# Experts' attention: 14 row-maximum jobs made ahead in the projection stage, and half of the stack copies on ScalarE's DMA queue

## The chip, the cores and the metric

The kernel runs on one core of a Trainium2 chip. The core has TensorE (matmuls), VectorE, ScalarE, GpSimd, and SyncE, which here only issues DMAs. The metric is the device time of one execution in microseconds; lower is better.

## What is computed

The reference is a small language-model tower over 2048 tokens. Two layers of embedding, banded attention and mixture of experts come first; the last block has four experts, and each runs over all 2048 tokens (x is 2048 x 128, the expert's width is 256, 16 heads of 16). What matters here is the attention inside each expert:

```python
qkv = h @ aiw + aib                    # h: 2048 x 256
q, k, v = heads(...)                   # 16 heads of 16
attn = softmax(einsum('bhqd,bhkd->bhqk', q, k) * SCALE)   # full, 2048 x 2048 per head
o = einsum('bhqk,bhkd->bhqd', attn, v)
h = o @ aow + aob
```

After the attention each expert's output feeds two LSTMs, one in each direction, over the 2048 positions.

## The kernel before, in words

`layer1_experts` calls `expert_front` in a hardware loop over the four experts, then `lstms` once for all, then `expert_back` per expert. `expert_front` goes through `project_heads` and `full_attention`, each a block in which the five engines have their own instruction streams, joined by semaphores. A block ends when all its streams have ended.

The query and key values are held as pairs of half-precision numbers, a high and a low part. `project_heads` computes them with TensorE, ScalarE writes the high part (line 1085) and VectorE the low part (line 1095), and SP then copies the strips of each head into two stacks, `g_qs` and `g_ks` (lines 1041 and 1043): six DMAs of 64 KB for each of 16 heads. Eight heads depend on the first half of the projections (m = 0), eight on the second (m = 1). A pair of heads shares one column of a stack.

The attention of a head group (4 heads, g) and a block of 512 queries (b) is a unit; there are 16 units, four blocks for each of four groups. In a unit 16 key tiles are gone through. For each tile TensorE makes four scores (line 1137, one per head, 128 keys x 512 queries), ScalarE the four exponentials (line 1188), TensorE the four products with the values (line 1159), which sum up in bank 3. Scores use banks 0 to 2.

The softmax needs each query's maximum before the exponential. `Highest` finds it ahead of time: `multiply(unit, m)` (line 977) makes scores of 128 queries against 512 keys for two heads into two of banks 4 to 7, `reduce(unit, m)` (line 984) takes their maxima on VectorE. There are 32 such jobs for a unit (`PAIR_JOBS`). After the 32nd, `negate` (lines 989 to 992) makes one small tile of negated maxima, and `place` (line 1005) copies it with 16 DMAs on SP's queue into a row of `g_qs`, where the score matmul adds it as the 49th row. `scores` for the first tile of a unit waits for these copies (`c.placed`).

Unit 0's 32 jobs are made in `project_heads`, beside the value projections. The other 15 units' jobs are made in `full_attention`: four at its start, then two per key tile, so TensorE's job stream is four jobs ahead. A job waits until the reduction two jobs earlier is done. When all units' jobs are made, `maximum()` does nothing.

The order of TensorE's stream in a tile k is written out by hand: a job, scores 0 and 1, a job, score 2, the values of tile k - 1, score 3. ScalarE follows the scores, and after the first tile of a unit copies bank 3 of the unit before to SBUF (line 1182). VectorE makes the reductions only. `project_heads` ends once SP has seen the first maxima placed and all stacks filled.

Of the kernel before, what the change touches and what calls it, by code (L numbers as in the profile page):

```python
# [738 lines left out]
KT = W // P  # L739
# [5 lines left out]
PAIR_JOBS = 2 * 4 * BLKS  # L745
ROW_SCALE = 2.0 ** 15
PROB_SLOTS = 12
GATES = 4 * W
MT = GATES // P
UNITS = KT * EXPERTS  # L750
PRODUCT = 2.0 ** 11
HALVES = 2
ROWS = 2 * EXPERTS
QUARTER = GATES // 4
COLS = QUARTER // HALVES
# [252 lines left out]
def project_heads(c, hT, win, bin_, bqk, oT, qs, ks, v4, highest):  # L1008


    nc = c.nc
    sides = [(s, m) for m in range(KT) for s in range(2)]
    heads_per = P // HD
    split = oT[:, :, :].bitcast(F16).rearrange("p g (x t) -> p (g x) t", t=T)
    with ExitStack() as mem:
        scale = c.sb(mem, "p_row_scale", [P, P], F16)

        def high(s, m):
            return split[:, 2 * s + m, :]

        def low(s, m):
            return split[:, 4 + 2 * s + m, :]

        def strip(h):
            return slice(HD * (h % heads_per), HD * (h % heads_per) + HD)

        def stack_part(stack, h, n):
            at = 64 * (h % 2) + HD * n
            return stack[at:at + HD, h // 2, :]

        with nc.Block() as block:
            @block.sync
            def _(sp):
                sp.wait_ge(c.vectored, 1)
                for row in (STACK, 64 + STACK):
                    sp.dma_start(ks[row:row + 1, :, :].rearrange("o p (x n) -> o (p x) n", n=P), scale[:, :]).then_inc(c.loaded, 16)
                for m in range(KT):
                    sp.wait_ge(c.evacuated, 8 * (m + 1))
                    for h in range(m * heads_per, (m + 1) * heads_per):
                        for n, part in enumerate((high, high, low)):  # L1040
                            sp.dma_start(stack_part(qs, h, n), part(0, m)[strip(h), :]).then_inc(c.stacked[h // 2], 16)
                        for n, part in enumerate((high, low, high)):
                            sp.dma_start(stack_part(ks, h, n), part(1, m)[strip(h), :]).then_inc(c.stacked[h // 2], 16)
                sp.wait_ge(c.turned, 1)
                highest.place(sp, 0)
                sp.wait_ge(c.placed[0], 16 * highest.PLACES)
                for p in range(HEAD_PAIRS):
                    sp.wait_ge(c.stacked[p], 16 * 12)
                sp.wait_ge(c.loaded, 32)

            @block.gpsimd
            def _(pool):
                nc.gpsimd.memset(v4[:, :, :, HD + 1:32], 0.0)
                nc.gpsimd.memset(v4[:, :, :, HD:HD + 1], 1.0)

            @block.tensor
            def _(pe):
                for j in range(4 * len(sides)):
                    (s, m), b = sides[j // 4], j % 4
                    if j >= 4:  # L1060
                        pe.wait_ge(c.evacuated, j - 3)
                    for k in range(KT):
                        last = nc.tensor.matmul(c.psum[:, j % 4, :], win[:, k, s * W + m * P:s * W + (m + 1) * P],
                                                hT[:, k, b * BLK:(b + 1) * BLK], start=(k == 0), stop=(k == KT - 1))
                    last.then_inc(c.multiplied, 1)
                for i in range(TILES):
                    j = 4 * len(sides) + i
                    pe.wait_ge(c.evacuated, j - 3)
                    for k in range(KT):
                        last = nc.tensor.matmul(c.psum[:, j % 4, 0:W], hT[:, k, i * P:(i + 1) * P], win[:, k, 2 * W:3 * W],  # L1070
                                                start=(k == 0), stop=(k == KT - 1))
                    last.then_inc(c.multiplied, 1)
                    for n in (2 * i, 2 * i + 1):
                        if n % 16 == 0:
                            pe.wait_ge(c.stacked[n // 16], 16 * 12)
                        if n >= 2:
                            pe.wait_ge(c.reduced, n - 1)
                        highest.multiply(0, n).then_inc(c.scored, 1)

            @block.scalar  # L1080
            def _(act):
                for j in range(4 * len(sides)):
                    (s, m), b = sides[j // 4], j % 4
                    act.wait_ge(c.multiplied, j + 1)
                    nc.scalar.activation(high(s, m)[:, b * BLK:(b + 1) * BLK], c.psum[:, j % 4, :], ACT.Identity,
                                         bias=bqk[:, s * KT + m:s * KT + m + 1]).then_inc(c.activated, 1)

            @block.vector
            def _(dve):
                nc.vector.memset(scale[:, :], ROW_SCALE).then_inc(c.vectored, 1)  # L1090
                nc.vector.memset(highest.rows16[:, :, GH * 4:], 0.0)
                for j in range(4 * len(sides)):
                    (s, m), b = sides[j // 4], j % 4
                    dve.wait_ge(c.activated, j + 1)
                    nc.vector.scalar_tensor_tensor(out=low(s, m)[:, b * BLK:(b + 1) * BLK], in0=c.psum[:, j % 4, :],
                                                   scalar=bqk[:, s * KT + m:s * KT + m + 1],
                                                   in1=high(s, m)[:, b * BLK:(b + 1) * BLK], op0=ALU.add,
                                                   op1=ALU.subtract).then_inc(c.evacuated, 1)
                for i in range(TILES):
                    j = 4 * len(sides) + i  # L1100
                    dve.wait_ge(c.multiplied, j + 1)
                    nc.vector.tensor_tensor(v4[:, i, :, 0:HD], c.psum[:, j % 4, 0:W].rearrange("p (h d) -> p h d", d=HD),
                                            bin_[:, 2 * W:3 * W].rearrange("p (h d) -> p h d", d=HD), ALU.add).then_inc(c.evacuated, 1)
                    for n in (2 * i, 2 * i + 1):
                        dve.wait_ge(c.scored, n + 1)
                        highest.reduce(0, n).then_inc(c.reduced, 1)
                dve.wait_ge(c.reduced, PAIR_JOBS)
                highest.negate(Chain(dve, c.stepped), 0).then_inc(c.turned, 1)
        c.clear()


def full_attention(c, qs, ks, v4, oT, highest):
# [5 lines left out]
    with ExitStack() as mem:  # L1118
        probs = c.sb(mem, "t_probs", [P, PROB_SLOTS, BLK])

        with nc.Block() as block:
            @block.tensor
            def _(pe):
                made = [PAIR_JOBS]

                def scores(n):

# [12 lines left out]
                def maximum():  # L1140

                    unit, m = divmod(made[0], PAIR_JOBS)
                    if unit == BLOCKS:
                        return
                    done = made[0] - PAIR_JOBS
                    if done >= 2:
                        pe.wait_ge(c.reduced, done - 1)
                    highest.multiply(unit, m).then_inc(c.scored, 1)
                    made[0] += 1

                def values(k):
# [6 lines left out]
                    for h in range(GH):  # L1158
                        last = nc.tensor.matmul(c.psum[32 * h:32 * h + 32, OUT, :], v4[:, t, GH * g + h, :],  # L1159
                                                probs[:, (GH * k + h) % PROB_SLOTS, :], start=(t == 0), stop=(t == TILES - 1))  # L1160
                    last.then_inc(c.valued, 1)

                for n in range(4):
                    maximum()
                for k in range(BLOCKS * TILES):
                    maximum()
                    scores(GH * k)
# [9 lines left out]
            def _(act):  # L1177
# [6 lines left out]
                for n in range(BLOCKS * CHUNKS):  # L1184
                    act.wait_ge(c.multiplied, n + 1)
                    if n >= PROB_SLOTS:
                        act.wait_ge(c.valued, (n - PROB_SLOTS) // GH + 1)
# [6 lines left out]
            @block.vector  # L1194
            def _(dve):
                step = Chain(dve, c.stepped)
                for unit in range(1, BLOCKS):
                    for m in range(PAIR_JOBS):
                        n = (unit - 1) * PAIR_JOBS + m
                        dve.wait_ge(c.scored, n + 1)  # L1200
                        highest.reduce(unit, m).then_inc(c.reduced, 1)
                    dve.wait_ge(c.reduced, unit * PAIR_JOBS)
                    highest.negate(step, unit).then_inc(c.turned, 1)

            @block.sync
# [419 lines left out]
```

## Time and profile before

| | |
|---|---|
| median of three runs | 15935.44 us (15932.95 to 15941.2) |
| the profiled execution | 15934.39 us |
| its span | 15932.8 us |
| TensorE busy, share of the span | 13553.1 us, 85% |
| VectorE busy | 10394.7 us, 65% |
| ScalarE busy | 5780.0 us, 36% |
| mean granted TensorE clock | 0.939 |

The span covers all stages one after the other, so the shares are averages over stages with different limits; the expert fronts lie between 1.6 and 6.3 ms, the LSTMs behind them. In the rows below "PE" is TensorE's matmuls, "PEld" its weight loads, "DVE" VectorE, "ACT" ScalarE, "POOL" GpSimd, "SPq" DMAs issued by SyncE. The granted clock is 1.00 at 2.4 GHz and 0.50 at 1.2 GHz. "L1137" is line 1137. In a timeline row the columns are start (us), length (us), engine, line, operation, out<-in, shapes, count, and in brackets the engine's idle time before it with what released it. Rows with a count above one run several instructions together.

### The profile page before, as it was taken

How to read it: one execution, taken by the hardware profiler on the slowest of the kernel's cores; microseconds unless marked ns; L12 is line 12 of the kernel's file. 1: busy time of each engine (PE TensorE's matmuls, PEld its weight loads, DVE VectorE, ACT ScalarE, POOL GpSimd, SP SyncE). 2: the span in 40 equal slices, each digit the busy share in tenths (PEclk: the TensorE clock that was granted, in tenths of full speed). 3: DMA queues.
4: the chain of work that ended last, by engine and by line, in shares of the span. 5: the costliest groups of instructions: out<-in, count | busy, mean ns of one | idle time of the engine just before them, and what ended most of it. 6: DMA issues, size and time to landing. Idle time of an engine off the chain costs nothing. (4 is left out here: it accounts for less than half of the span.)

```text
span 15932.8 us, 1234531 instructions
## 1 busy us (share of the span) xinstructions
PE 13553.1 (85%) x551472; PEld 9597.8 (60%) x551472; DVE 10394.7 (65%) x42306; ACT 5780.0 (36%) x21940; POOL 943.3 (6%) x4275
## 2 busy tenths in 40 slices
PE   6999588688787786999999999999999999999965
PEld 5656212212212212888888888888888888888832
DVE  4885684674774773666666666666666666666622
ACT  3224374363462561333333333333333333333321
POOL 0000000000000000001010100101010100101000
PEclk8999788888888887999999999999999999999988
DMA  0000101101101002000000000000000000000000
GB/s 5 17 18 1 22 1 38 36 1 54 20 1 57 17 1 78 7 9 11 9 11 9 11 9 7 11 9 11 9 11 9 11 8 8 11 9 11 7 33 35
DMA packets 226457, 254.38 MB, mean 16 GB/s; under 512 B 35920, under 2 KB 202304, under 8 KB 217920
## 3 DMA queue, kind: packets, MB, share of 16 engines
q1 hardware_dynamic: 219424, 232.13, 5.3%
q0 software_dynamic: 6688, 17.84, 0.4%
q8 instruction: 194, 3.18, 0.1%
q14 instruction: 151, 1.24, 0.0%
HBM read 138.16 MB, written 84.97 MB: 14 GB/s over the span
## 5 line engine op out<-in xcount | busy, mean ns | idle before, releaser
L1358 PE MATMUL banks<-l_wh,l_state 128*16 128x128 f16 x524288 | 8047.3, 219 | 828.3 <-DVE l_state L1430 641.5
L1358 PEld LDWEIGHTS banks<-l_wh,l_state 128*16 128x16 f16 x524288 | 7369.1, 90 | 1506.6 <-DVE l_state L1430 780.4
L984 DVE TENSOR_REDUCE r_best<-banks 128x2 f32<-128x1024 f32 x2048 | 2406.8, 1218 | 607.7 <-PE banks L977 584.3
L1379 ACT ACTIVATE l_gates<-l_z 128x24 f32<-128x24 f32 x4096 | 912.2, 223 | 4916.0 <-DVE l_z L1415 4897.9
L1188 ACT ACTIVATE t_probs<-banks 128x512 f32<-128x512 f32 x4096 | 2129.0, 603 | 957.5 <-PE banks L1137 956.6
L1137 PE MATMUL banks<-g_qs,g_ks 49*128 49x512 f16 x4096 | 1330.4, 421 | 428.6 <-DMA g_qs<-r_turned 392.6
L1413 DVE STREAM_TRANSPOSE l_turned<-banks 128x128 f32<-128x128 f32 x4096 | 1295.4, 316 | 286.8 <-PE banks L1358 180.6
L1418 DVE TENSOR_TENSOR l_kept<-l_gates,l_cell 128x8 f32<-128x8 f32 x4096 | 685.3, 167 | 1196.5 <-ACT l_gates L1379 1196.5
L1137 PEld LDWEIGHTS banks<-g_qs,g_ks 49*128 49x128 f16 x4096 | 316.8, 97 | 1889.4 <-ACT t_probs L1188 1243.2
L1426 DVE TENSOR_TENSOR l_state<-l_opened,l_squashed 128x8 f16<-128x8 f32 x4096 | 808.2, 197 | 826.6 <-ACT l_squashed L1387 825.7
L1444 POOL COPY l_past<-l_h 128x8 f32 x4096 | 809.2, 198 | 8003.0 <-DVE l_state L1430 8002.6
L1387 ACT ACTIVATE l_squashed<-l_cell 128x8 f32<-128x8 f32 x4096 | 855.2, 209 | 1092.4 <-DVE l_cell L1422 1092.4
L1159 PE MATMUL banks<-t_probs,g_v 128*32 128x512 f32 x8192 | 1235.7, 679 | 3.0 <-ACT t_probs L1188 2.7
L977 PE MATMUL banks<-g_ks,g_qs 48*128 48x512 f16 x4096 | 1068.8, 410 | 153.6 <-PEq L71 81.0
L1383 ACT ACTIVATE banks<-l_xin 128x128 f32 x4096 | 1069.2, 261 | 0.0
L1423 DVE TENSOR_SCALAR l_opened<-l_gates,l_held 128x8 f32<-128x8 f32 x4096 | 923.8, 226 | 0.0
L1430 DVE TENSOR_TENSOR l_state<-l_h,l_state 128x8 f16<-128x8 f32 x4096 | 803.5, 196 | 142.0
L1415 DVE TENSOR_TENSOR l_z<-l_turned 128x32 f32<-128x32 f32 x4096 | 786.8, 192 | 139.7
L1381 ACT ACTIVATE l_gates<-l_z 128x8 f32<-128x8 f32 x4096 | 788.1, 192 | 0.0
L1422 DVE TENSOR_TENSOR l_cell<-l_kept,l_fresh 128x8 f32<-128x8 f32 x4096 | 682.7, 167 | 139.5
L1420 DVE TENSOR_TENSOR l_fresh<-l_gates 128x8 f32<-128x8 f32 x4096 | 685.4, 167 | 0.0
L1428 DVE TENSOR_TENSOR l_h<-l_opened,l_squashed 128x8 f32<-128x8 f32 x4096 | 656.9, 160 | 0.0
(262 smaller groups left out, 7933.0 us busy)
## 6 DMA issues: line engine op xcount, KB each, us to landing
projections<-p_stage SPq DMA_DIRECT2D x128, 512.0 KB, 3.2
l_xin<-projections SPq DMA_DIRECT2D x1024, 64.0 KB
g_qs<-r_turned SPq DMA_DIRECT2D x1024, 0.2 KB
hidden_states<-l_past POOLq DMA_DIRECT2D x128, 128.0 KB, 3.3
b_past<-hidden_states SPq DMA_DIRECT2D x16, 1024.0 KB
m_weights<-in_L_ffn_w SPq DMA_DIRECT2D x192, 64.0 KB, 1.9
g_qs<-f_oT SPq DMA_DIRECT2D x192, 64.0 KB, 2.3
g_ks<-f_oT SPq DMA_DIRECT2D x192, 64.0 KB, 2.4
```

Source lines behind the costliest of these rows:

```text
L977: last = c.nc.tensor.matmul(c.psum[:, 4 + 2 * (m % 2) + hh, :], self.qs[at:at + STACK, p, b * BLK + i * P:b * BLK + (i + 1) * P], self.ks[ ...
L984: return c.nc.vector.tensor_reduce(self.best[:, unit % 2, 2 * m:2 * m + 2], c.psum[:, 4 + 2 * (m % 2):6 + 2 * (m % 2), :], AX, ALU.max)
L1137: nc.tensor.matmul(c.psum[:, n % 3, :], ks[row:row + STACK + 1, p, t * P:(t + 1) * P], qs[row:row + STACK + 1, p, b * BLK:(b + 1) * BLK], ...
L1159: last = nc.tensor.matmul(c.psum[32 * h:32 * h + 32, OUT, :], v4[:, t, GH * g + h, :], probs[:, (GH * k + h) % PROB_SLOTS, :], start=(t == ...
L1188: nc.scalar.activation(probs[:, n % PROB_SLOTS, :], c.psum[:, n % 3, :], ACT.Exp, scale=float(HD) ** -0.5).then_inc(c.exponents, 1)
L1358: last = nc.tensor.matmul(c.psum[32 * j:32 * j + ROWS * HALVES, d, 0:COLS], state[:, d, at:at + ROWS * HALVES], wh[:, part, d, e, k, first ...
L1379: nc.scalar.activation(gates[:, d, 0:3 * UNITS], z[:, d, 0:3 * UNITS], ACT.Sigmoid, scale=1 / PRODUCT).then_inc(sems["gated"][d], 1)
L1383: nc.scalar.activation(c.psum[:, d, 0:COLS], xin[:, d, q, bass.ds(at, 1), :].rearrange("p a c -> p (a c)"), ACT.Copy, scale=PRODUCT).then_ ...
L1387: nc.scalar.activation(squashed[:, d, :], cell[:, d, :], ACT.Tanh).then_inc(sems["squashed"][d], 1)
L1413: nc.vector.transpose(turned[:, d, :], c.psum[:, d, 0:COLS]).then_inc(dve_step[d], 1)
L1423: nc.vector.tensor_scalar(opened[:, d, :], gate(d, 2), held[:, :], None, ALU.mult).then_inc(dve_step[d], 1)
L1444: nc.gpsimd.tensor_copy(past[:, d, q, :, bass.ds(at, 1)].rearrange("p n a -> p (n a)"), h[:, d, :]).then_inc(sems["kept"][d], 1)
```

## The change

A constant `LEAD = 14` is added. `project_heads` makes the first 14 jobs of unit 1 behind unit 0's 32, on TensorE and on VectorE (there behind the negation of unit 0). `full_attention` no longer makes four jobs at its start; its counters and waits are shifted by `LEAD`. The stack copies are put into a function `stack_heads(queue, m)`; the heads of m = 0 stay on SP's queue, those of m = 1 are issued by ScalarE behind its last activation of the stage. The number of jobs, scores, values and DMAs is unchanged.

```diff
+LEAD = 14
@@ project_heads
+        def stack_heads(queue, m):
+
+            queue.wait_ge(c.evacuated, 8 * (m + 1))
+            for h in range(m * heads_per, (m + 1) * heads_per):
+                for n, part in enumerate((high, high, low)):
+                    queue.dma_start(stack_part(qs, h, n), part(0, m)[strip(h), :]).then_inc(c.stacked[h // 2], 16)
+                for n, part in enumerate((high, low, high)):
+                    queue.dma_start(stack_part(ks, h, n), part(1, m)[strip(h), :]).then_inc(c.stacked[h // 2], 16)
+
@@ sync
-                for m in range(KT):
-                    sp.wait_ge(c.evacuated, 8 * (m + 1))
-                    for h in range(m * heads_per, (m + 1) * heads_per):
...
+                stack_heads(sp, 0)
                 sp.wait_ge(c.turned, 1)
                 highest.place(sp, 0)
@@ tensor
+                for n in range(LEAD):
+                    pe.wait_ge(c.reduced, PAIR_JOBS + n - 1)
+                    highest.multiply(1, n).then_inc(c.scored, 1)
@@ scalar
+                stack_heads(act, 1)
@@ vector
                 highest.negate(Chain(dve, c.stepped), 0).then_inc(c.turned, 1)
+                for n in range(LEAD):
+                    dve.wait_ge(c.scored, PAIR_JOBS + n + 1)
+                    highest.reduce(1, n).then_inc(c.reduced, 1)
@@ full_attention, tensor
-                made = [PAIR_JOBS]
+                made = [PAIR_JOBS + LEAD]
...
-                    done = made[0] - PAIR_JOBS
+                    done = made[0] - PAIR_JOBS - LEAD
...
-                for n in range(4):
-                    maximum()
                 for k in range(BLOCKS * TILES):
                     maximum()
                     scores(GH * k)
@@ full_attention, vector
-                    for m in range(PAIR_JOBS):
-                        n = (unit - 1) * PAIR_JOBS + m
+                    for m in range(LEAD if unit == 1 else 0, PAIR_JOBS):
+                        n = (unit - 1) * PAIR_JOBS + m - LEAD
...
-                    dve.wait_ge(c.reduced, unit * PAIR_JOBS)
+                    dve.wait_ge(c.reduced, unit * PAIR_JOBS - LEAD)
```

## Rows read from the trace of the kernel before

**Rows 1.** Busy time by stretch: seam, first and fourth attention, most of the LSTMs.

```profile
core 0: us, PE busy (x) PEld busy (x) DVE busy (x) ACT busy (x) POOL busy (x), PEclk, DMA share, GB/s
1849.00:1866.70 17.70, 0.00 (x0) 0.00 (x0) 0.49 (x3) 0.00 (x0) 0.00 (x0) 0.50 0.24 41
1866.70:2648.10 781.40, 665.11 (x4032) 144.18 (x4032) 572.19 (x525) 539.75 (x1041) 0.00 (x0) 0.86 0.00 1
...
5297.00:6078.40 781.40, 664.87 (x4032) 144.14 (x4032) 572.19 (x525) 539.69 (x1041) 0.00 (x0) 0.86 0.00 1
6300.00:15200.00 8900.00, 8037.13 (x523616) 7359.63 (x523620) 6168.40 (x36815) 2855.64 (x16363) 900.13 (x4213) 1.00 0.03 9
```

**Rows 2.** Waits, first attention stage: who waited for whom, total, times, longest.

```profile
PE banks L1137 <- DMA g_qs<-r_turned: 98.2, 15, 7.0
```

**Rows 3.** Timeline, end of unit 0 in the first expert.

```profile
1907.60 5.77 DVE L984 TENSOR_REDUCE r_best<-banks 128x2 f32<-128x1024 f32 x5
1907.70 9.83 SPq L1005 DMA_DIRECT2D g_qs<-r_turned  x16
...
1911.50 0.39 PE L1137 MATMUL banks<-g_qs,g_ks 49*128 49x512 f16 x1
...
1918.58 0.61 PE L1137 MATMUL banks<-g_qs,g_ks 49*128 49x512 f16 x2 [6.47 <-DMA g_qs<-r_turned]
```

**Rows 4.** Timeline, key tiles in the middle of unit 14.

```profile
2545.67 28.65 DVE L984 TENSOR_REDUCE r_best<-banks 128x2 f32<-128x1024 f32 x24 [0.76 <-PE banks L977]
...
2558.06 0.39 PE L1137 MATMUL banks<-g_qs,g_ks 49*128 49x512 f16 x1
...
2559.79 2.06 ACT L1188 ACTIVATE t_probs<-banks 128x512 f32<-128x512 f32 x4 [0.33 <-PE banks L1137]
...
2560.45 0.39 PE L1137 MATMUL banks<-g_qs,g_ks 49*128 49x512 f16 x1
```

**Rows 5.** Timeline, end of the projection stage and start of the attention stage.

```profile
1849.34 0.21 DVE L992 STREAM_TRANSPOSE r_turned<-r_rows 128x32 f16<-128x32 f16 x1
...
1854.76 62.77 SPq L1005 DMA_DIRECT2D g_qs<-r_turned  x32
1866.75 1.28 ACT L1188 ACT_TABLE_LOAD   x1 [60.94 <-PEq L71]
...
1867.43 9.14 DVE L984 TENSOR_REDUCE r_best<-banks 128x2 f32<-128x1024 f32 x8 [17.88 <-PE banks L977]
...
1871.38 0.63 PE L1137 MATMUL banks<-g_qs,g_ks 49*128 49x512 f16 x2
...
1882.46 0.39 PE L1137 MATMUL banks<-g_qs,g_ks 49*128 49x512 f16 x1
```

**Rows 6.** One line's instructions, duration min/median/max in ns, first and last start.

```profile
L1041 SPq DMA_DIRECT2D g_qs<-f_oT x48: 507/590/1400, 1792.9 to 1852.2; - x48
```

**Rows 7.** Timeline, last tiles of unit 14, and unit 15 to its copy.

```profile
2576.10 0.60 PE L1137 MATMUL banks<-g_qs,g_ks 49*128 49x512 f16 x3
...
2578.49 0.39 PE L1137 MATMUL banks<-g_qs,g_ks 49*128 49x512 f16 x1
...
2618.33 1.03 PE L1137 MATMUL banks<-g_qs,g_ks 49*128 49x512 f16 x3
...
2622.02 1.03 PE L1137 MATMUL banks<-g_qs,g_ks 49*128 49x512 f16 x3
...
2644.18 0.60 PE L1137 MATMUL banks<-g_qs,g_ks 49*128 49x512 f16 x1
...
2647.48 0.60 ACT L1182 ACTIVATE f_oT<-banks 128x512 f32<-128x512 f32 x1 [2.06 <-PE banks L1159]
```

**Rows 8.** Busy time by stretch: unit 0; two tiles without maxima; last unit; projection loop.

```profile
1880.00:1907.00 27.00, 26.76 (x185) 6.33 (x181) 26.54 (x24) 22.93 (x45) 0.00 (x0) 1.00 0.00 1
...
2573.70:2578.50 4.80, 3.85 (x29) 0.89 (x25) 1.23 (x4) 4.15 (x9) 0.00 (x0) 1.00 0.00 0
2582.50:2647.40 64.90, 56.87 (x200) 7.06 (x200) 0.00 (x0) 33.63 (x65) 0.00 (x0) 0.50 0.00 1
...
1819.00:1848.00 29.00, 19.37 (x85) 8.90 (x84) 29.00 (x35) 0.00 (x0) 0.00 (x0) 1.00 0.62 103
```

More of the change, by code:

```diff
@@ L1036, in _ @@
                     sp.dma_start(ks[row:row + 1, :, :].rearrange("o p (x n) -> o (p x) n", n=P), scale[:, :]).then_inc(c.loaded, 16)
-                for m in range(KT):
-                    sp.wait_ge(c.evacuated, 8 * (m + 1))
-                    for h in range(m * heads_per, (m + 1) * heads_per):
[L1040 to L1043, printed above, removed]
+                stack_heads(sp, 0)
                 sp.wait_ge(c.turned, 1)
```

## The prediction

> **What bounds the kernel now.** I read the table of stages first. The LSTM stage takes 8.9 of the 15.9 ms and the change does not touch it; four attention stages of 781.4 us each come before it, one per expert, and the change lies in them and in the 17.7 us of near-silence ahead of each [rows 1]. Inside a stage I read the waits: TensorE stood still for 98.2 us in 15 pieces for the same DMAs, the small copies of the row maxima into `g_qs` [rows 2]. So the question is how these 15 stalls arise and what sets the pace between them.
>
> The timeline of a unit's end [rows 3] shows the stall. VectorE negates the maxima of unit 1 and goes on with the first jobs of unit 2 at 1907.60; SP issues the 16 copies from 1907.70, 9.83 us long; the last score of unit 0 starts at 1911.50, and the first score of unit 1 only at 1918.58, 1.05 us behind the last issue (1907.70 + 9.83 = 1917.53). From the last maximum to placed rows it is thus 0.6 + 9.83 + 1.05 = 11.5 us. With 4 jobs ahead and two per key tile, job 32 of a unit is issued in tile 13 of 16, so only two tiles cover these 11.5 us: 11.5 - 2 x 2.39 = 6.7 us stay open, and the row shows 6.47.
>
> Between the stalls a tile takes 2.39 us [rows 4], from one third score to the next (2558.06 to 2560.45). In it the third score waits for an exponential, the values matmuls follow it, the fourth score follows these, and its exponential frees the next third score: a loop of TensorE and ScalarE. VectorE runs beside it at 28.65 / 24 = 1.194 us per reduction, two per tile, so it has hardly any air there. At two other places it does one in 9.14 / 8 = 1.143 us [rows 5] and one in 5.77 / 5 = 1.154 us [rows 3], so its floor is about 2.3 us per tile, just below the loop.
>
> The last unit has no maxima left, yet its tiles take 2622.02 - 2618.33 = 3.69 us [rows 7], because TensorE is at its lower level, 1.2 GHz (granted clock 0.50), for the whole of it; two tiles earlier, also without maxima, a tile took 2578.49 - 2576.10 = 2.39 us at 1.00, 2.4 GHz [rows 7, 8]. The clock fell in the stall between them.
>
> **Part by part, one expert.** Times are those of the first expert; the fourth has the same length to 0.1 us and the same busy times [rows 1].
>
> *Stack copies.* SP issues 96 at a median 0.59 us, from 1792.9 until the maxima copies start at 1854.76, though VectorE had turned the maxima at 1849.55 [rows 5, 6]. With 48 of them on ScalarE's queue, SP is free by about 1824 and starts the 16 copies at 1849.6. ScalarE has nothing else to do from 1805.8 to the next stage (the table load at 1866.75 stands behind 60.94 us of idleness [rows 5]). No row has a DMA issue on ScalarE. The nearest is SP's 0.59 us: 48 x 0.62 us, with the gaps between them, end at 1836. Up to 59 / 48 = 1.2 us each would cost nothing, so I take zero; only beyond that would the stage end later. One queue made a DMA share of 0.62 [rows 8], so two together would want about 1.2 and stretch the 17 us in which both run to some 21. Nobody waits for the late pairs; TensorE's maxima need pairs 0 and 1 only, both on SP.
>
> *Fourteen jobs in the projection stage.* They fill VectorE's idle time behind 1849.55. Behind the wait on `scored` nothing but these jobs is queued; behind TensorE's waits on `reduced` nothing at all. Cost: 14 x 1.143 = 16.0 us, to 1865.6. SP with its copies is done at 1849.6 + 9.83 + 1.05 = 1860.5, so VectorE now ends the stage. Before, SP ended it: 1854.76 + 9.83 + 1.05 = 1865.6. The two are equal, so the attention stage starts at 1866.7 as before: **0 us**. Bounds: at 1.194 each it ends 0.7 us later; a stage cannot end before 1860.5, so at most 5 us sooner if fewer us per job were needed. I take 0. In this sum the second queue alone buys nothing: VectorE hides it.
>
> *The four jobs at the head of the attention stage.* The first score starts at 1871.38, 4.6 us into the stage; now it can start after one job, about 0.4 us in, and its exponential waits for the table load to end at 1.28 us: **-4.0 us**. The slow start at 1.2 GHz stays as it was (fourth score of tile 3 at 1882.46 [rows 5]).
>
> *The fourteen regular unit ends.* From the fourth score of unit 0's last tile (1911.50 [rows 3]) to that of unit 14 (2578.49 [rows 7]) it is 666.99 / 14 = 47.64 us per unit. With 14 jobs ahead job 32 goes out in tile 8; seven tiles, 16.7 us, cover the 11.5 us with some 5 us to spare, so no stall and no fall of the clock. What is late next is the loop itself: 16 x 2.39 = 38.24 us. To it I add VectorE's negation: 0.6 us in its queue, of which the loop felt 0.37 (1882.46 + 12 x 2.39 = 1911.14 against 1911.50), and ScalarE's copy of the finished unit, 0.59 us in a tile with 0.33 us of air (0.33 is 2.39 less four exponentials in 2.06 [rows 4]): about 0.28. That is 38.9 us per unit. Bounds: nothing for both (38.24), or all of both (39.4). Gain 47.64 - 38.9 = 8.75, x 14 = **-122.5 us**.
>
> *The last unit.* Now 65.69 us (2578.49 to 2644.18), its stall and sixteen tiles of about 3.69. After: 16 x 2.39 + 0.28 = 38.5, if the clock stays up: **-27.2 us**. The tail behind the last score takes 2647.48 + 0.59 - 2644.18 = 3.9 us at 1.2 GHz; I put 2.6 at 2.4 GHz: **-1.3 us**.
>
> Sum: 4.0 + 122.5 + 27.2 + 1.3 = 155.0 us per expert, 620 for four. The profiled execution took 15934.4 us (span 15932.8), the median of the runs is 1 us above it: 15935.4 - 620 = **15315 us**.
>
> **Will the clock stay up without the maxima?** They run out seven tiles before the last unit, so 23 tiles go without them. For: in the projection loop TensorE was busy 19.37 of 29 us and kept 1.00, and in the two tiles without maxima it was busy 3.85 of 4.80 us at 1.00 [rows 8]. Against: in the last unit 56.87 busy of 64.90 us, stall included, did not lift it from 0.50 [rows 8]. The one speaks of keeping the clock, the other of regaining it, and after the change it need only be kept.
> The Trainium skill (TensorE: Matmul & The Clock Gate, Part 1) says that the engine is slow by default, that sustained activity releases it and idleness takes it back. By it the last unit, busy for most of its time, should have risen, and a drop after the change would be regained at little cost to the sum; that unit's rows do not agree, so I price a drop as lasting.
>
> **Rivals.**
> *A, the clock drops in the tail (0.20).* Then 16 to 23 tiles cost 1.30 us more each, and 1.3 at the end: 22 to 31 us per expert, 88 to 125 in all: 15403 to 15440 us.
> *B, the stall stays (0.03).* That needs the rows to be placed more than 5 us later than the present 11.5 us, or the lead to be eaten at the unit ends. Against it: each unit makes and uses 32 jobs. Only the head is gained then, 16 us: about 15920.
> *C, slower (0.03).* TensorE settles at 1.2 GHz for the attention stage, as in the present last unit, since no stall and refill lies at the unit ends any more. Tiles of 3.69 us make 256 x 3.69 + 6 = 951 us in place of 781: 170 more per expert, 16615 us in all. It decides from 155 / 1.30 = 119 slow tiles of 256 on. Against: with maxima TensorE went up from 0.50 after each stall, and held 1.00 over the 27 us shown of unit 0 [rows 8].
> *D, VectorE becomes the pace (inside the forecast's own range).* If 1.194 us is its floor, a unit costs 39.1 and not 38.9: 13 us in all.
>
> **Numbers.** Forecast 0.74, A 0.20, B 0.03, C 0.03. The forecast's own range is 15315 less 36 (negation and copy free) to 15315 plus 28 (both in full). With A's upper end and some us for the stage seam: 15270 to 15445. Faster by over 0.2% (32 us, about what a measurement can tell): 0.94 (forecast and A) and half of B, 0.95; within 0.2% 0.02; slower 0.03.
>
> **What the profile after will show.** Right: no wait of TensorE for `g_qs<-r_turned` at unit ends; `placed` copies done two tiles ahead of use; reductions from 1849.6 to 1865.6 in the projection stage and the attention stage starting near 1866.7; fourth scores 38.9 us apart by unit; tiles of 2.39 us at granted clock 1.00 in the last unit; a stage of about 626 us in place of 781. Wrong: a last unit at 0.50 (A); a unit period over 39.5 (an unseen wait in the loop); ScalarE's 48 issues ending behind 1866 (its issue is dearer than 1.2 us, and the stage starts later); a stage seam later than 1868.

## The result and the profile after

| | before | after |
|---|---|---|
| median | 15938.32 us (4 runs beside it) | 15362.43 us (15360.74 to 15365.55, 4 runs) |
| ratio | | 0.9637, 95% interval 0.962 to 0.9654 |
| profiled execution | 15934.39 us, span 15932.8 | 15360.74 us, span 15359.1 |
| mean granted clock | 0.939 | 0.959 |

The kernel is 3.6% faster. The forecast was 15315 us with a range of 15270 to 15445: the time lies 47 us above the forecast. The two spans differ by 573.7 us where the sum had 620.

Waits of the first attention stage after, the four longest. This is the view of [rows 2], and its row is gone: nobody waits for `g_qs<-r_turned` any more.

```profile
PEld banks L1148 <- ACT t_probs L1197: 324.4, 513, 1.7
ACT t_probs L1197 <- PE banks L1148: 102.4, 240, 1.6
PEld banks L978 <- DVE r_best L985: 81.3, 216, 0.9
ACT L1197 <- PEq L71: 60.4, 1, 60.4
```

ScalarE copies each finished unit once (line 1191 after), so these copies mark the units. The timeline of the first expert around its last units, then that of the second:

```profile
2392.70 0.59 ACT L1191 ACTIVATE f_oT<-banks 128x512 f32<-128x512 f32 x1
2431.57 0.59 ACT L1191 ACTIVATE f_oT<-banks 128x512 f32<-128x512 f32 x1
2470.07 0.59 ACT L1191 ACTIVATE f_oT<-banks 128x512 f32<-128x512 f32 x1
2526.53 0.60 ACT L1191 ACTIVATE f_oT<-banks 128x512 f32<-128x512 f32 x1 [2.06 <-PE banks L1170]
...
3476.62 0.59 ACT L1191 ACTIVATE f_oT<-banks 128x512 f32<-128x512 f32 x1
3514.02 0.60 ACT L1191 ACTIVATE f_oT<-banks 128x512 f32<-128x512 f32 x1 [1.19 <-PE banks L1170]
```

A unit takes 2431.57 - 2392.70 = 38.87 us, and this figure (38.86 or 38.87) stands thirteen times in a row in each of the four experts, where it was 47.64 on average. The next one takes 38.50: the negation in it is the last one, and VectorE has no jobs behind it. The last takes 56.46 in the first expert and 37.40 in the second. The stretches of the whole stages and of these last units show why; their columns are those of [rows 1]:

```profile
1883.10:2527.20 644.10, 621.57 (x4004) 140.07 (x4004) 554.65 (x511) 538.10 (x1041) 0.00 (x0) 0.95 0.01 1
2889.50:3514.60 625.10, 599.94 (x4004) 140.16 (x4004) 554.60 (x511) 538.08 (x1041) 0.00 (x0) 0.99 0.01 1
2473.20:2526.50 53.30, 49.16 (x174) 6.04 (x173) 0.00 (x0) 28.54 (x56) 0.00 (x0) 0.50 0.00 0
3476.60:3514.00 37.40, 29.84 (x186) 6.67 (x186) 0.00 (x0) 31.59 (x62) 0.00 (x0) 1.00 0.00 1
```

Two stages take 644 us and two 625, where all took 781.4 [rows 1]. The whole difference of 19 us is the clock of the last unit, 0.50 in the first and third expert, 1.00 in the second and fourth. In the first expert TensorE waits for the copy of the finished sum in the last unit's first tile, and the tile behind it is slow:

```profile
2470.80 1.06 PE L1170 MATMUL banks<-t_probs,g_v 128*32 128x512 f32 x8 [0.19 <-ACT f_oT L1191]
2471.80 0.77 PE L1148 MATMUL banks<-g_qs,g_ks 49*128 49x512 f16 x3
2472.88 0.55 PE L1148 MATMUL banks<-g_qs,g_ks 49*128 49x512 f16 x1 [0.31 <-ACT t_probs L1197]
2473.35 1.94 PE L1170 MATMUL banks<-t_probs,g_v 128*32 128x512 f32 x8
```

The seam ahead of the second expert's attention (VectorE's last negation, its fourteen reductions, SP's copies, the first item of the attention stage):

```profile
2860.32 1.89 ACTq L1039 DMA_DIRECT2D g_ks<-f_oT  x3
...
2872.19 0.22 DVE L990 TENSOR_REDUCE r_neg<-r_best 128x16 f32<-128x64 f32 x1
...
2872.79 15.89 DVE L985 TENSOR_REDUCE r_best<-banks 128x2 f32<-128x1024 f32 x14
...
2872.89 9.93 SPq L1006 DMA_DIRECT2D g_qs<-r_turned  x16
...
2889.58 1.28 ACT L1197 ACT_TABLE_LOAD   x1 [59.71 <-PEq L71]
```

VectorE ends at 2888.68, SP at 2882.82, so VectorE's jobs end the stage, as forecast. ScalarE issues three copies in 1.89 us, 0.63 each, and is done at 2862.2, long before. From the negation to the attention stage it is 17.39 us; before it was 18.55 in the same expert:

```profile
2991.81 0.22 DVE L989 TENSOR_REDUCE r_neg<-r_best 128x16 f32<-128x64 f32 x1
...
3010.36 1.28 ACT L1188 ACT_TABLE_LOAD   x1 [60.86 <-PEq L71]
```

This is the largest difference of the four. In the other experts the stretch was 17.9 us before, and it is 17.3 after, so the change shortens it by 0.7 us on average.

One part of the missing 47 us lies outside the change. The first expert's attention starts at 1883.2, not at 1866.8. The 16 us arise in the attention of the second layer, whose code is the same; its ScalarE stream begins and ends with these table loads (first pair before, second pair after):

```profile
1179.41 1.28 ACT L412 ACT_TABLE_LOAD   x1 [20.11 <-PEq L71]
...
1587.09 1.28 ACT L176 ACT_TABLE_LOAD   x1 [10.87 <-PEq L721]
```

```profile
1180.23 1.28 ACT L412 ACT_TABLE_LOAD   x1 [20.04 <-PEq L71]
...
1604.22 1.28 ACT L176 ACT_TABLE_LOAD   x1 [10.72 <-PEq L721]
```

That is 407.7 us before and 424.0 after. The granted clock of the 55 us behind the first load is 0.91 before and 0.59 after (the same stretch of either profile, before first):

```profile
1180.00:1235.00 55.00, 47.05 (x250) 30.71 (x251) 30.08 (x62) 24.15 (x58) 0.00 (x0) 0.91 0.00 1
```

```profile
1180.00:1235.00 55.00, 51.77 (x195) 37.93 (x195) 22.82 (x50) 20.44 (x49) 0.00 (x0) 0.59 0.00 1
```

The profiles of the eleven experiments below show the same stretch with three lengths, 408 us in two of them, 411 to 412 in five, 424 in four, in kernels of all kinds. It is not a property of the change. The same holds, in small, for the projections ahead of the negation, whose code is also the same: from the stage's first table load (line 176) to the negation it takes between 128.2 and 132.1 us, with one queue as with two, and the longer times go with a lower granted clock.

### The profile page after: what moved, and what is told of

Read it like the earlier page. It is cut to its first block and busy times, and to the rows that moved or that the text cites. A ratio compares the mean times of both kernels' runs of the same rounds, so it can differ in the third digit from the quotient of the medians.

```text
span 15359.1 us, 1234531 instructions
## 1 busy us (share of the span) xinstructions
PE 13390.0 (87%) x551472; PEld 9604.6 (63%) x551472; DVE 10389.7 (68%) x42306; ACT 5778.6 (38%) x21940; POOL 943.3 (6%) x4275
## 3 DMA queue, kind: packets, MB, share of 16 engines
q10 hardware_dynamic: 6144, 12.60, 0.5%
## 5 line engine op out<-in xcount | busy, mean ns | idle before, releaser
L1148 PE MATMUL banks<-g_qs,g_ks 49*128 49x512 f16 x4096 | 1241.7, 390 | 55.7 <-ACT t_probs L1197 37.4
L1170 PE MATMUL banks<-t_probs,g_v 128*32 128x512 f32 x8192 | 1120.5, 619 | 14.2 <-ACT f_oT L1191 11.5
L978 PE MATMUL banks<-g_ks,g_qs 48*128 48x512 f16 x4096 | 1010.3, 393 | 109.8 <-DVE r_best L985 98.9
```

What stands on the lines that cost most here:

```text
L978: last = c.nc.tensor.matmul(c.psum[:, 4 + 2 * (m % 2) + hh, :], self.qs[at:at + STACK, p, b * BLK + i * P:b * BLK + (i + 1) * P], self.ks[ ...
L1148: nc.tensor.matmul(c.psum[:, n % 3, :], ks[row:row + STACK + 1, p, t * P:(t + 1) * P], qs[row:row + STACK + 1, p, b * BLK:(b + 1) * BLK], ...
```

## The experiments

The theory is that the gain is the stall at 60 unit ends and the clock lost in it; the seam is set by whichever of VectorE and SP ends last; the last units are a matter of whether TensorE keeps its clock. Its rivals are that the second queue is what pays, or that the last units fall for another reason. In each line below the time is the median of all its runs, beside the median of the kernel before in its group.

**Each part alone.** First the jobs without the queue:

```diff
                 stack_heads(sp, 0)
+                stack_heads(sp, 1)
...
-                stack_heads(act, 1)
```

> The fourteen jobs in the projection stage and the counters as in the changed kernel, but all 96 stack copies on SP's queue. Theory: the second queue buys nothing, since VectorE's 14 reductions (16.0 us) end the stage at the same moment as SP's copies would (both 16 us behind the end of unit 0's maxima): the time of the changed kernel, 15362 us, give or take the clock of the last units (19 us for each one that falls to 1.2 GHz; two of four fell in the changed kernel). Rival: the second queue is what brings the stage's end forward, by 5 us per expert: 15382 us and attention stages that start 5 us later behind the last VectorE reduction of unit 0.

Measured: 15316.65 us (15304.57 to 15327.66) against 15931.94, ratio 0.9615 (0.9599 to 0.9631). In its profile all four last units hold 1.00 and the four attention stages take 625 to 626 us. That, with 412 us for the second layer's attention, is why its time lies below that of the changed kernel. The seam of its second expert:

```profile
2846.18 0.22 DVE L990 TENSOR_REDUCE r_neg<-r_best 128x16 f32<-128x64 f32 x1
...
2852.65 9.92 SPq L1006 DMA_DIRECT2D g_qs<-r_turned  x16
...
2864.55 1.28 ACT L1197 ACT_TABLE_LOAD   x1 [60.68 <-PEq L71]
```

It is 18.37 us against 17.39 with both queues. SP issues its last copy by 2862.57 and VectorE ends at 2862.66. The attention stage follows 1.9 us behind VectorE, where it followed 0.9 us behind in the changed kernel, so it is SP's copies, which still have to land, that end the stage here. Over the four experts the stretch is 18.1 to 18.9 us against 17.3 to 17.4. So beside fourteen jobs the second queue is worth 1.0 us per expert, neither zero nor the rival's 5. All of the large gain is the jobs.

Then the queue without the jobs: `stack_heads` as in the change, four jobs at the attention's head as before.

> The kernel before with half of the stack copies on ScalarE's queue, nothing else. Theory: SP starts the 16 copies of the first maxima 5.1 us sooner, nothing else is late there, so each stage seam is 5 us shorter: 20 us in all, 15918 us, and the stall of 6.5 us at each unit end stays. Rival: ScalarE's 48 issues or the shared DMA engines end later than SP's and take the place, no gain, 15938 us.

Measured: 15920.76 us (15901.41 to 15928.36, 10 runs) against 15931.94, ratio 0.9992 (0.9982 to 1.0002): a gain of 11 us in the medians that the interval doesn't part from none. Its profile shows the seam clearly (second expert):

```profile
3011.16 0.22 DVE L989 TENSOR_REDUCE r_neg<-r_best 128x16 f32<-128x64 f32 x1
...
3011.86 9.93 SPq L1005 DMA_DIRECT2D g_qs<-r_turned  x16
...
3023.76 1.28 ACT L1192 ACT_TABLE_LOAD   x1 [55.66 <-PEq L71]
```

12.60 us in place of 18.55; over the four experts 12.6 to 12.7 in place of 17.9 to 18.5, 5.4 us each on average and 22 us in all. Against that the two profiles show stretches that have nothing to do with the queue: the second layer's attention took 424 us here and 408 before, the four projections up to the negation took 10 us more together, and one last unit of four rose to 1.00 and took about 20 us less. So the 5.4 us are seen in the stage, and the total does not show them apart from this scatter. The stall stays, as expected.

**The head of the stage.** The changed kernel with `LEAD = 4`: against the queue alone, only four jobs have moved.

> The changed kernel with 4 jobs ahead, made in the projection stage. Against the queue-only kernel (15921 us) just four jobs have changed their place. Theory: the stage seam is SP's, as there, and the head of the attention stage is 4.0 us shorter: 16 us less, 15905 us; the unit ends keep their stall of 6.5 us and their 47.7 us. Rival: the earlier start meets the table load and the slow clock and gives nothing back: 15921 us.

Measured: 15897.18 us (15888.38 to 15908.5, 10 runs) against 15927.31, ratio 0.9981 (0.9972 to 0.9991). Between the groups that is 0.0011 below the queue alone, 17 us, with intervals that overlap. By the profile the fourth score of tile 3 in the second expert comes 10.9 us behind the stage's table load (3017.48 against 3006.54), where it was 1882.46 - 1866.75 = 15.7 in the first expert before [rows 5] and in the second as well: 4.8 us per expert.

**How many jobs.** `LEAD = 10`:

> The changed kernel with 10 jobs ahead in place of 14. Theory: the rows are placed 11.6 us behind the last maximum, five tiles (12.0 us) cover that, so no stall; the stage seam is 4 x 1.14 = 4.6 us shorter per expert, 18 us in all: 15344 us, give or take 19 us for each last unit whose clock falls or holds in another way. Rival: the cover is short, TensorE waits again for the copies, 0.5 to 2.4 us at each of 60 unit ends, 30 to 140 us, and 15370 to 15490 us.

Measured: 15291.82 us (15288.97 to 15295.26) against 15931.94, ratio 0.960 (0.9584 to 0.9616). No wait for the copies, every regular unit 38.87 us again, four stages of 625.1 us, none of the last units slow. This seam is 12.80 us (VectorE's negation to the table load):

```profile
2835.14 0.22 DVE L990 TENSOR_REDUCE r_neg<-r_best 128x16 f32<-128x64 f32 x1
...
2835.73 11.36 DVE L985 TENSOR_REDUCE r_best<-banks 128x2 f32<-128x1024 f32 x10
...
2835.84 9.93 SPq L1006 DMA_DIRECT2D g_qs<-r_turned  x16
...
2847.94 1.28 ACT L1197 ACT_TABLE_LOAD   x1 [55.87 <-PEq L71]
```

4.6 us less than with fourteen, to the tenth. Ten jobs are enough, and the four more only lengthen the seam. Fewer would hardly shorten it further: the kernel with no jobs here and both queues had 12.6 us, set by SP. It has the lowest median of all kernels here.

The same with all copies on SP's queue:

> Ten jobs ahead, but all stack copies on SP's queue. Theory: with ten jobs VectorE ends 11.4 us behind the negation and no longer hides SP; SP with 96 copies ends the stage 5.6 us later than with 48, from the last negation to the attention stage 18.4 in place of 12.8 us, so 4 x 5.6 = 22 us more than ten jobs with both queues: 15314 us. Rival: the second queue is worth nothing here either, 15292 us.

Measured: 15314.79 us (15312.26 to 15341.67) against 15927.31, ratio 0.9622 (0.9606 to 0.9638). Its seam is 17.77 us (2850.85 to 2868.62), 5.0 more than with both queues, here and as the mean of four, somewhat less than the 5.6 expected. So the second queue pays as soon as VectorE no longer hides SP. The medians alone do not show this: they differ by 23 us, where the four seams make 20 us and the unchanged second layer (423.5 against 407.7 us in the profiles) would make another 16.

`LEAD = 8`:

> 8 jobs ahead. Theory: job 32 of a unit goes out in tile 11, four tiles, 9.6 us, cover 11.6 us and more with the second of the two jobs' place in the tile, so a stall of 1 to 2 us comes back at each of 60 unit ends: 60 to 120 us more than with ten, 15350 to 15410 us, if the clock survives so short a pause. Rival: the pause also costs the clock at each end, 5 to 9 us per unit as before: 15600 us and more.

Measured: 15520.67 us (15516.39 to 15524.67) against 15932.4, ratio 0.9742 (0.9726 to 0.9759): 229 us more than with ten, between both expectations. The wait for the copies is back, 33.4 us in 15 pieces on the weight loads of the first expert, and it costs more than itself. Waits, then the timeline at one unit end, then stretches just before the pause, behind it, and in the last unit:

```profile
PEld banks L1148 <- DMA g_qs<-r_turned: 33.4, 15, 2.5
```

```profile
2074.40 0.39 PE L1148 MATMUL banks<-g_qs,g_ks 49*128 49x512 f16 x2 [1.67 <-DMA g_qs<-r_turned]
```

```profile
2069.00:2072.00 3.00, 2.98 (x24) 0.56 (x16) 2.97 (x4) 2.67 (x6) 0.00 (x0) 1.00 0.01 0
2074.40:2080.00 5.60, 5.60 (x33) 1.27 (x34) 3.58 (x3) 4.13 (x8) 0.00 (x0) 0.70 0.02 4
2500.00:2552.00 52.00, 47.89 (x173) 5.83 (x165) 0.00 (x0) 27.51 (x54) 0.00 (x0) 0.50 0.00 0
```

Here the clock fell behind a pause of 1.67 us. It did so at 45 of the 60 unit ends of the four experts; at the other 15 it held. A regular unit takes about 41.8 us here, 2.9 more than 38.87, and the last unit of three experts runs at 0.50 to its end (57.61 from copy to copy; 37.40 in the other). The expectation of 60 to 120 us had the clock survive; at most unit ends it did not.

**The clock of the last unit.** The changed kernel once more, unchanged:

> The changed kernel once more, on the chip of this group. Theory: its median of 15362 us holds about 38 us for two last units of four in which the clock fell and 16 us for an unchanged stretch ahead of the experts in which it also fell; where a clock falls hangs on when the stretch begins, so on another chip or in another execution the time may be anywhere from 15305 (no fall) to 15380 us. Rival: these falls belong to the kernel, 15362 within 5 us again, and lead only on SP's queue is truly faster by 45 us.

Measured: 15334.49 us (15319.07 to 15356.95) against 15932.4, ratio 0.9626 (0.961 to 0.9642): 28 us below the first group of runs, with a spread of 38 us. In its profile one of four last units falls, in the third expert. Here are its matmuls at that place:

```profile
4440.37 1.07 PE L1170 MATMUL banks<-t_probs,g_v 128*32 128x512 f32 x8 [0.19 <-ACT f_oT L1191]
4441.37 0.77 PE L1148 MATMUL banks<-g_qs,g_ks 49*128 49x512 f16 x3
4442.44 0.48 PE L1148 MATMUL banks<-g_qs,g_ks 49*128 49x512 f16 x1 [0.31 <-ACT t_probs L1197]
4442.85 1.93 PE L1170 MATMUL banks<-t_probs,g_v 128*32 128x512 f32 x8
```

This is the place at which both falls of the first profile began: three falls, each right behind the wait for the copy in the last unit's first tile, 589.8 to 589.9 us behind the start of its stage; the slow values matmuls come 2.5 us behind that wait. The last units that hold have the same wait, so it alone does not decide. So the 19 us per fall do not belong to the kernel as such, and part of the 47 us above the forecast is chance.

What sets the falls apart is where the granted clock stands at the stage's start. Each attention stage begins at 0.50 and rises some microseconds later. Over its first 10 us the mean granted clock is 0.69 in the three experts whose last unit fell. Here are the first and second expert of the first profile, of which the first fell:

```profile
1883.16:1893.16 10.00, 9.86 (x51) 2.35 (x55) 8.00 (x7) 8.06 (x15) 0.00 (x0) 0.69 0.01 2
2889.58:2899.58 10.00, 9.91 (x51) 2.33 (x55) 7.78 (x7) 7.93 (x15) 0.00 (x0) 0.67 0.01 2
```

In the 17 other last units without filler that entered at 1.00 and held (the changed kernel twice, the jobs alone, both kernels with ten jobs) the same figure is 0.56 to 0.67 or 0.70 to 0.73, and never 0.69. So whether a last unit falls goes with the moment at which its stage begins, not with its code.

Filler in all tiles without maxima, in the changed kernel (`made[0]` goes on counting; the matmuls repeat unit 15's and nobody reads them):

```diff
-                    if unit == BLOCKS:
+                    if unit >= BLOCKS:
+                        pe.wait_ge(c.reduced, min(made[0], BLOCKS * PAIR_JOBS + 1) - PAIR_JOBS - LEAD - 1)
+                        highest.multiply(BLOCKS - 1, m)
+                        made[0] += 1
                         return
```

> The changed kernel in which TensorE goes on with two jobs per tile when all maxima are made: they repeat matmuls of unit 15 into the job banks, nobody reads them, and the output stays that of the reference. Theory: in the changed kernel the clock fell in the last unit of two of four experts (19 us each) because a tile without maxima at the unit's change leaves TensorE too little to do; with the filler all four last units take 38.5 us at 1.00: 38 us less, 15324 us. Rival one: the clock falls for another reason (a long full-speed stretch before it): no gain, 15362 us. Rival two: the filler matmuls lengthen the tile above 2.39 us: later than 15324 by 92 tiles times the excess.

Measured: 15316.85 us (15306.77 to 15322.9) against 15931.94, ratio 0.9616 (0.960 to 0.9632). All four last units hold 1.00; the first one:

```profile
2455.00:2492.00 37.00, 35.62 (x245) 8.32 (x242) 0.00 (x0) 31.75 (x62) 0.00 (x0) 1.00 0.00 1
```

It is 35.62 of 37 us busy where the second expert after had 29.84 of 37.40, with the same 37.40 from copy to copy: the filler costs nothing. The unit before the last takes 38.50 us with filler too, so it is not TensorE's missing jobs that make it shorter than 38.87. Two of these four stages (the third and fourth expert) began like those that fell, and held; this is the third:

```profile
3846.41:3856.41 10.00, 9.85 (x51) 2.35 (x55) 7.96 (x7) 8.03 (x15) 0.00 (x0) 0.69 0.01 2
```

Filler only in the last two tiles of unit 14 and the first two of unit 15:

> The changed kernel with filler only in the two tiles on either side of the change to the last unit (eight jobs, nobody reads them). Theory: the clock falls only where a tile without maxima meets the wait for the copy of the finished sum, so these eight jobs are enough to hold the clock in all four last units: units of 38 us, and no stretch at 0.50 in them. Rival: any tile without maxima can lose the clock, so the falls move elsewhere into the last unit and one or two of four still show 0.50.

Measured: 15318.31 us (15304.42 to 15327.99) against 15932.4, ratio 0.9613 (0.9597 to 0.9629). Again no fall in four, and again two stages (the second and third expert) began at 0.69. This is the second:

```profile
2874.18:2884.18 10.00, 9.86 (x51) 2.35 (x55) 7.96 (x7) 8.02 (x15) 0.00 (x0) 0.69 0.01 2
```

And with ten jobs:

> Ten jobs ahead and the filler matmuls in all tiles without maxima (nobody reads them, the output stays that of the reference). Theory: each of the four last units holds 1.00 whatever the start, so the time is that of ten jobs alone where no last unit falls, 15292 us, and its runs lie closer together. Rival: the filler costs by itself, more than 10 us on top of 15292.

Measured: 15304.88 us (15289.42 to 15307.79) against 15927.31, ratio 0.9608 (0.9592 to 0.9625). All four hold, but they held with ten jobs without filler too; its runs do not lie closer together, and the 13 us above that kernel go with the unchanged stretch of 423.5 us in this profile.

Taken together: of 20 last units entered at 1.00 without filler (the changed kernel twice, the jobs alone, both kernels with ten jobs) three fell; of twelve with filler none. With a chance of 3 in 20 each, twelve would hold by luck 14% of the time (0.85 to the twelfth). The comparison is sharper among the seven stages that began at 0.69, all with fourteen jobs: the three without filler fell, the four with filler held. If the filler did nothing, only one in 35 ways of placing three falls among seven would look like this. That makes it likely that the filler prevents the falls. It is not proof, as the cases are few and the 0.69 was found afterwards.

What it does in the other direction is shown by the kernel before with the same filler:

> The kernel before with filler matmuls in the tiles that have no maxima (they repeat matmuls of unit 15, nobody reads them, the output stays that of the reference). Theory: the last unit starts at 1.2 GHz behind its stall and stays there because such tiles leave TensorE idle between scores; with two jobs per tile it is busy throughout and rises, as at the other 14 unit ends: the last unit takes about 47 in place of 66 us, 4 x 18 = 72 us less than the kernel before. Rival: the clock stays down for the last unit for another reason: the tiles get longer with the filler, 0.8 us each, 4 x 16 x 0.8 = 50 us more.

Measured: 15867.7 us (15853.47 to 15873.13, 5 runs) against 15932.4, ratio 0.9961 (0.9947 to 0.9975): 65 us less. The last unit enters at 0.50 behind its stall, with slow matmuls as in [rows 7], and then rises; timeline, and a stretch of it:

```profile
2590.43 0.61 PE L1137 MATMUL banks<-g_qs,g_ks 49*128 49x512 f16 x2 [6.82 <-DMA g_qs<-r_turned]
...
2591.82 1.93 PE L1163 MATMUL banks<-t_probs,g_v 128*32 128x512 f32 x8
...
2598.67 1.06 PE L1163 MATMUL banks<-t_probs,g_v 128*32 128x512 f32 x8
```

```profile
2595.00:2632.00 37.00, 35.82 (x241) 8.37 (x242) 0.00 (x0) 31.38 (x61) 0.00 (x0) 0.97 0.00 1
```

From the second-to-last copy to the last it is 38.12 us (2594.82 to 2632.94), where the kernel before took 57.6. All four experts do so. So more work on TensorE made the last unit shorter by 19.5 us, four times. Without filler it rose in one of four experts of the queue-only kernel and in one of four with eight jobs ahead, and in none of the kernel before or of the one with four jobs ahead. The four units make 78 us; the medians show 65, and the profile, of the fastest of the five runs, 81.

## Why the prediction held, and where it did not

*The stall.* Right: 11.5 us from the last maximum to placed rows, two tiles of cover before, seven after. Its waits are gone.

*The fourteen regular units.* Right to the tenth: 38.87 us against 38.9. Unit 14 points to the split between the two small terms, since it has a copy, and its negation holds up no job behind it: 38.50 - 38.24 = 0.26 for the copy (0.28 forecast), 38.87 - 38.50 = 0.37 for the jobs that the negation holds up (0.37). No run takes out the one or the other alone.

*The head.* Forecast 4.0 us; 4.8 by the kernel with four jobs moved, and in the changed kernel 4.7 to 4.9 (fourth score of tile 3 at 10.7 to 10.9 us, before 15.7). "The slow start at 1.2 GHz stays as it was" did not hold: the granted clock of the first 10 us was 0.50 before and is 0.67 to 0.70 after. How much of the extra 0.8 us is due to that is not shown.

*The seam and the second queue.* "Equal, 0 us" and "the second queue alone buys nothing". Nearly: the seam became 0.7 us shorter on average, and without the queue it would be 1.0 us longer than it is. The 14 reductions took 15.89 us (16.0 forecast), ScalarE's issues 0.63 us each, inside the bound of 1.2. That step should have asked what the four last jobs buy: nothing, and 4.6 us per expert is what they cost.

*The last unit.* This is the step that failed: "if the clock stays up", at 0.74 for all four units. It stayed up in two of four, and three of four in the second profile. Where it did, the unit took the forecast 38.5 us from fourth score to fourth score. A fallen unit costs 56.46 - 37.40 = 19.1 us plus nearly 1 us behind it, where rival A had 22; A's case came true by half, at 2 x 19 = 38 us. The argument from two tiles and from the projection loop was too weak: both say that the clock can be kept at that load, not that it will be at every unit's change, and neither contains the wait for the copy, nor the moment at which the stage begins, on which it turned. That two of the four fell in these runs, and not none or one, is luck, and so is part of the 47 us. The price was nearly right: such a fall lasts. That rule of the Trainium skill (TensorE: Matmul & The Clock Gate, Part 1), that sustained activity releases the engine, agrees with the filler kernel, whose last unit rose once two jobs per tile filled it; the last unit without them, busy 49.16 of 53.30 us at 0.50, did not rise.

*The rest of the difference.* 16 us are the unchanged second layer, which no term of the sum spoke of. The account of the two spans: attention stages -587 us (4 x 781.4 less 2 x 644.1 less 2 x 625.1), the second layer +16, all else -3, together -574. Against the sum of the forecast, 46 us are missing: 38 for the two falls and 16 for the second layer, less 5 by which the four stages without a fall would be shorter than forecast (625.1 us, where 781.4 - 155 makes 626.4), less the 3 of all else.

*Rivals B, C, D.* None came true. Rival B's mechanism is what eight jobs show, at a higher price than its wait because of the clock.

## What to carry over

Work out how far ahead a producer must run from the full latency behind it (here negation, 16 small DMAs issued one after another, and landing: 11.6 us) and the consumer's pace, and stop there: ten jobs cover it, eight don't and lose the clock at three pauses of four, fourteen lengthen the stage that makes them. Price a short TensorE pause with the slow matmuls behind it, and look at stages in which TensorE runs at 0.50 with small gaps for their whole length: idle work can be cheaper there than idleness. Before comparing versions that differ by 20 us in 15,000, look for unchanged stretches that differ by as much.

## What the runs showed that was not expected

- Behind a pause of 1.67 us in TensorE's matmuls the granted clock was 0.70 on average for 5.6 us, after 1.00 ahead of it; with eight jobs this happened at 45 of 60 unit ends.
- The last units that fell were those whose stage had begun with a granted clock of 0.69 over its first 10 us: three of three without filler, none of four with it, and none of the other 17 without filler.
- Matmuls whose results nobody reads shortened the kernel before by 65 us.
- The same code, the second layer's attention, took 408, 412 or 424 us, with a granted clock of 0.91 or 0.59 in its first 55 us; the changed kernel itself had a median of 15362 in one group of runs and 15334 in another.
- With 8 jobs the stall costs about 44 us more per expert in the units, of which waits are at most 33.4, and up to 20 more in the last unit.
